# Counting products of a graph layer as two of 64 rows and 98 columns, one per destination tile

## What was changed

A counting product over 128 slots and 196 columns becomes two, over the 64 slots of one tile each and 98 columns; each writes the PSUM bank of its tile. The one-hots of high are 98 wide, and the second tile's indices are no longer raised, so that the stage before copies the two halves of the turned slots in one activation. The eviction reads the same 784 counts in another order.

```diff
@@ find_nodes, ScalarE
-            act.wait_ge(second_tile, 2)
             for d in range(DP):
                 act.wait_ge(turned, d + 1)
-                act.activation(turned_sb[:, d, 0, :], turned_ps[d % 2][:, 0, :], ACT.Copy)
-                act.activation(turned_sb[:, d, 1, :], turned_ps[d % 2][:, 1, :], ACT.Identity, bias=high_base[:, 0:1])\
-                    .then_inc(taken, 1)
+                act.activation(turned_sb[:, d, :, :], turned_ps[d % 2], ACT.Copy).then_inc(taken, 1)
@@ find_nodes, VectorE
-            dve.memset(high_base[0:SLOTS, :], 0.0).then_inc(second_tile, 1)
-            dve.memset(high_base[SLOTS:P, :], float(J)).then_inc(second_tile, 1)
@@ first_layer
-        high = sb("high", [P, HOTS, NBK // DUO, 2 * J, DUO], BF16)
+        high = sb("high", [P, HOTS, NBK // DUO, J, DUO], BF16)
@@ first_layer, VectorE
-                    dve.tensor_tensor(high[:, k % HOTS, :, :, :], ramp(0, 2 * J), ids(1, 2 * J), ALU.is_equal)\
+                    dve.tensor_tensor(high[:, k % HOTS, :, :, :], ramp(0, J), ids(1, J), ALU.is_equal)\
                         .then_inc(hot_ready, 1)
@@ first_layer, TensorE
                     for i in range(QUAD):
                         k, g = s // (NBK // QUAD) % HOTS, s % (NBK // QUAD)
-                        to = count[s % 2][:, i // 2, (i % 2) * 2 * J:(i % 2 + 1) * 2 * J]
-                        mm = pe.matmul(to, low[:, k, 2 * g + i // 2, :, i % 2], high[:, k, 2 * g + i // 2, :, i % 2], start=True, stop=True)
+                        for half in range(2):
+                            r = slice(half * SLOTS, (half + 1) * SLOTS)
+                            mm = pe.matmul(count[s % 2][:, half, i * J:(i + 1) * J], low[r, k, 2 * g + i // 2, :, i % 2],
+                                           high[r, k, 2 * g + i // 2, :, i % 2], start=True, stop=True)
                     mm.then_inc(counted, 1)
@@ first_layer, ScalarE
-                    to = win[:, h.b, :, :, s * QUAD:(s + 1) * QUAD].bitcast(FP8).rearrange("p h j (b n) -> p (h j) b n", b=2)
-                    act.activation(to, count[s % 2][:, :, 0:4 * J].rearrange("p b (n v) -> p v b n", n=2),
-                                   ACT.Copy, saturate=True).then_inc(taken, 1)
+                    act.activation(win[:, h.b, :, :, s * QUAD:(s + 1) * QUAD].bitcast(FP8),
+                                   count[s % 2][:, :, 0:4 * J].rearrange("p h (n j) -> p h j n", n=QUAD), ACT.Copy, saturate=True).then_inc(taken, 1)
```

More of the change, by code:

```diff
@@ L481, in find_nodes @@
         real = sb("real", [P, 1])
-        high_base = sb("high_base", [P, 1])
         x0 = sb("x0", [P, 2, JG, C])
@@ L501, in find_nodes @@
         spans, spans_in = sem("spans"), sem("spans_in")
-        x_clear, x_split, second_tile = sem("x_clear"), sem("x_split"), sem("second_tile")
+        x_clear, x_split = sem("x_clear"), sem("x_split")
         flagged, row_seen, row_used = (sem(n) for n in ("flagged", "row_seen", "row_used"))
```

## The program it belongs to

```python
def _lightgcn_layer(x, src, dst, num_nodes):
    msgs = x[src]
    summed = jax.ops.segment_sum(msgs, dst, num_segments=num_nodes)
    counts = jax.ops.segment_sum(jnp.ones((src.shape[0],), x.dtype), dst, num_segments=num_nodes)
    denom = jnp.maximum(counts, 1.0)
    return summed / denom[:, None]

for _ in range(3):
    x = _lightgcn_layer(x, src, dst, n)
# then: x = layernorm(x_in + x); a second network with MLPs on the nodes and edges; another layernorm
```

## Baseline

| | |
|---|---|
| time, median of 3 runs (lowest, highest) | 7463.73 us (7456.66, 7471.12) |
| the profiled execution: its time, its span | 7472.29 us, 7467.3 us |
| busy over the span: PE, PEld, DVE, ACT, POOL | 79%, 66%, 47%, 39%, 71% |
| busy in 600 to 800 us (layer one): PE, PEld, DVE, ACT, POOL | 196.68, 193.43, 181.81, 179.66, 142.97 of 200 us |

### One profiled run, no edit

How to read it: one execution, slowest core, us unless ns; L and a number is a source line. 1 busy time by engine, 2 the same in 40 slices (tenths; PEclk the granted TensorE clock), 3 DMA queues, 4 the chain that set the end, 5 groups by cost and what they waited for, 6 DMA issues and landing times. The chain is left out here.

```text
span 7467.3 us, 219875 instructions
## 1 busy us (share of the span) xinstructions
PE 5909.5 (79%) x80448; PEld 4948.2 (66%) x80850; DVE 3541.9 (47%) x7644; ACT 2894.4 (39%) x5496; POOL 5281.5 (71%) x5110
## 2 busy tenths in 40 slices
PE   2299999989999999957777777777777776777775
PEld 2199999989999999935555555555555554555554
DVE  6599988942222444433344444444444444444443
ACT  0288888830000111113443343343433343433333
POOL 5777766647776666647777777777777777777774
PEclk7599999999999999968888888888888888888887
DMA  5243334356665666635555555555555555555553
GB/s 145 80 146 140 134 142 142 134 192 229 216 225 208 211 210 212 205 92 137 142 142 143 146 144 142 145 143 143 141 147 142 142 144 143 143 142 146 142 143 95
DMA packets 647214, 1149.76 MB, mean 154 GB/s; under 512 B 396855, under 2 KB 455415, under 8 KB 628868
## 3 DMA queue, kind: packets, MB, share of 16 engines
q0 software_dynamic: 214304, 516.42, 27.7%
q1 hardware_dynamic: 416718, 589.89, 24.2%
q10 hardware_dynamic: 15142, 28.94, 1.3%
HBM read 926.86 MB, written 207.91 MB: 152 GB/s over the span
## 5 line engine op out<-in xcount | busy, mean ns | idle before, releaser
L1729 POOL DMA_INDIRECT edge_rows<-node_table,edge_et x3224 | 3146.5, 976 | 984.5 <-issue 947.8
L838 POOL DMA_INDIRECT two_rows<-x_parts,src_at x1120 | 1092.5, 975 | 568.4 <-issue 357.7
L1256 PE MATMUL two_acc<-x_parts,two_win 128*128 128x192 bf16 x16072 | 1393.2, 248 | 28.6 <-DMA two_win<-adjacency 17.4
L1256 PEld LDWEIGHTS two_acc<-x_parts,two_win 128*128 128x128 fp8e4 x16072 | 1349.9, 99 | 41.2 <-issue 30.0
L1923 DVE TENSOR_TENSOR edge_zx<-edge_zp,edge_rows 128x512 f32<-128x512 f32 x403 | 278.9, 692 | 1833.0 <-ACT edge_z L1828 1785.4
L1757 PE MATMUL edge_mp<-edge_h,edge_W 128*128 128x512 f32 x1612 | 1141.1, 847 | 0.0
L1018 ACT ACTIVATE one_win<-one_count 128x784 fp8e4<-128x784 f32 x1312 | 1073.9, 824 | 138.1 <-PE one_count L979 67.3
L1815 ACT ACTIVATE edge_yc<-edge_rows 128x512 f32<-128x512 f32 x403 | 254.1, 630 | 2196.5 <-DMA edge_rows<-node_table,edge_et 2196.5
L838 POOL DMA_INDIRECT one_rows<-x_parts,src_at x560 | 827.2, 1477 | 344.5 <-PE one_edge_acc L1042 181.6
L1789 PE MATMUL edge_seg<-edge_seg,edge_edge_now 128*1 128x66 f32 x6448 | 292.9, 228 | 802.4 <-ACT edge_seg L1844 800.3
L965 PE MATMUL one_acc<-x_parts,one_win 128*128 128x192 bf16 x8036 | 857.8, 245 | 0.5 <-ACT one_win L1018 0.5
(11 more groups left out here) (326 smaller groups left out, 10621.6 us busy)
## 6 DMA issues: line engine op xcount, KB each, us to landing
two_win<-adjacency SPq DMA_DIRECT2D x82, 3136.0 KB
adjacency<-one_win SPq DMA_DIRECT2D x41, 3136.0 KB
edge_near<-near_ids SPq DMA_DIRECT2D x403, 192.0 KB
edge_rows<-node_table,edge_et POOLq DMA_INDIRECT x3224
node_sums<-edge_seg SPq DMA_DIRECT2D x806, 33.0 KB
two_rows<-x_parts,src_at POOLq DMA_INDIRECT x1120
edge_yd<-y_parts SPq DMA_DIRECT2D x806, 12.0 KB
node_table<-two_row SPq DMA_DIRECT2D x49, 260.0 KB
```

Source lines behind the costliest of these rows:

```text
L838: pool.indirect_dma_start(rows[:, b % 2, e, :], None, XP.rearrange("p (j c) -> (p j) c", c=3 * C), bass.IndirectOffsetOnAxis(ap=src_at[:, ...
L1256: mm = pe.matmul(acc[b][:, half * 3 * C:(half + 1) * 3 * C], win[:, b, half, j, :].bitcast(FP8), now[:, j, :], start=(j == 0), stop=(j == ...
L1729: pool.indirect_dma_start(rows[:, h.b, t, :], None, T5, bass.IndirectOffsetOnAxis(ap=et[:, h.b, 0, t:t + 1].bitcast(I32), axis=0))\
```

## Timing with the edit

The kernel now needs 0.83% more time.

The changed kernel took 7527.41 us (median of 9 runs, 7514.02 to 7535.73) against 7465.29 us before (median of 10 runs beside them): ratio 1.0083, 95% interval 1.0073 to 1.0093, so 62 us slower.

A forecast was written before the change was run, and what follows sets the result against it. TensorE was taken to bound layer one, barely. Two changes a step at 0.20 to 0.30 us against 0.16 us saved gave 50 to 180 us over 1,312 steps, likeliest +56: 7520 us, range 7370 to 7680.

The forecast's parts named there:

- TensorE is the bound, barely: Layer one: TensorE sets the pace, busy 196.68 of 200 us, about 0.91 us per step of four counting products.
- ScalarE close behind at 0.84 us: Layer one's eviction: it moves the same 784 elements, so 0.84 us each stays its floor.
- halved one-hots are worth nothing: VectorE's upper one-hots, 1783 ns per four steps, are halved; TensorE doesn't wait for VectorE, so nothing was counted.
- the products side by side save 0.16 us a step: Layer one's counting products: two halves of 98 columns run together, taking 0.17 us a step, not 0.33.
- a change of tiling costs 0.10 to 0.15 us: Layer one, TensorE: each switch between full and 64-row products loses this time, twice a step 0.20 to 0.30 us.
- The sum: Layer one: change costs less the saving, 0.04 to 0.14 us more a step, over 1,312 steps 50 to 180 us.
- the stage before ends 2 us earlier: Stage before layer one: the single activation is worth some 2 us at its end.
- The case for faster: Layer one: 64-row products don't stop the array, ScalarE sets the pace at 0.84 us, 7372 us; chance of faster 0.38.
- The case for more than 7650 us: Layer one: the halves run one after the other and changes cost as much; no chance of its own, slower 0.54.

## Afterwards

### Why the prediction was right

The change made the kernel 62 us slower (7527.41 against 7465.29 us). The main cause: TensorE bounds layer one, and in 1,200 of its 1,312 steps it now goes from products over 128 rows to products over 64 rows and back. This pair of changes costs 0.21 us a step, and running the two halves side by side gives back 0.16 us. The kernels that show it, with the median step at full clock (a step with seven full products, 621 to 638 of them in each trace, from the start of one counting block to the next):

| kernel | time, us | step, ns |
|---|---|---|
| before: four counting products a step, 128 rows, 196 columns | 7468.20 | 926 |
| before, with one product of 64 rows and one column more in each step | 7729.12 | 1139 |
| changed, but with eight products over all 128 rows, 98 columns | 7498.08 | 946 |
| changed, but with both halves from rows 0 to 63 | 7789.44 | 1157 |
| changed: eight products of 64 rows, 98 columns, two halves | 7527.41 | 979 |
| changed, with a full product moved between the counting products (two changes more) | 7786.63 | 1184 |

The cost of a pair of changes is seen three times: 213 ns from one short product added to the kernel before, 205 ns from two more changes with the same instructions, and 211 ns from taking products that cannot overlap from 128 to 64 rows. The gain from running side by side is 178 ns (1157 less 979), and against the kernel before it is less the 20 ns that eight short products cost over four long ones: 158 ns. So the first of these costs, from a kernel without any of the change, less this gain gives 55 ns a step, beside 53 measured. The times alone would put the gain at 262 us, 0.20 us a step, but the run with both halves from the same rows had 72 us of the stage at a granted clock of 0.50, and the changed kernel 24 us; 26 of the 262 us lie in those steps. What inside the engine takes the time at a change isn't shown.

Point by point:

- That TensorE is the bound, barely, and ScalarE close behind at 0.84 us: right. TensorE stayed busy for 196.10 of 200 us in a stretch of the stage, the eviction stayed at 824 ns, and ScalarE's idle time grew by 64 us (138.1 to 201.9), about the loss.
- That halved one-hots are worth nothing: right. The upper one-hot fell from 1783 to 970 ns, 267 us of VectorE's time, and its wait for the counting products rose from 66.1 us to 349.0 us. The counting loads waited for the one-hots for 19.2 us before and 17.1 us after.
- That the products side by side save 0.16 us a step: right in mechanism and in size, 0.16 us. The products start 3 to 4 ns apart in pairs, 22 ns apart on average, where they stand 48 ns apart when forced onto the same rows. The size came out by two terms that the prediction did not have and that cancel: side by side is worth 0.18 us, and eight short products cost 0.02 us more than four long ones.
- That a change of tiling costs 0.10 to 0.15 us: right at its low end. Two cost 0.21 us. Both ways show it: from a full product to the next counting product it is 178 ns between starts and not 82, and from the last counting product to the full one 135 ns and not the 45 of the kernel with eight products over 128 rows. The figure was read from one gap of 0.16 us in another stage, ahead of the weight load of a one-row fp32 matmul (its own load, where the prediction speaks of the next one). That such a gap carries over to 64-row bf16 products was not known then, and a chance of 0.38 for faster said so; that the likeliest value was put at the low end was in part luck.
- The sum was 0.04 us a step, 52 us, put at +56, at the low end of 50 to 180 us; measured were 0.05 us a step and 62 us. Two things that the sum left out also nearly cancel, which is luck: 9.5 us gained in the steps without full products between, and 8 us lost around pauses of TensorE and at a granted clock of 0.50 behind them.
- That the stage before ends 2 us earlier: right; the first counting load, which opens layer one, comes at 344.6 instead of 346.6 us.
- The case for faster was that 64-row products do not stop the array, with 7372 us; the three costs above rule it out. The case for more than 7650 us was that the halves run one after the other and the changes cost as much. The kernel with both halves from the same rows is that case, and it took 7789.44 us. How the kernel would do with fewer changes per step was not tried; PSUM has room for the counts of two steps only.

The Trainium skill, page "TensorEngine Tiling (Array Packing)", section "Key Properties", states that "Changing tiling mode (not just tile) drains the TensorE", and that different tiles can load and multiply in parallel. The traces here agree with both: 0.21 us for a change and its return, and 22 against 48 ns between starts. The Trainium skill, page "TensorE: Matmul & The Clock Gate", section "Back-to-back issue gap", gives about 81 ns for a product of 128 columns in a stream with weight loads, and N / 2.4 + 2.5 ns, 43 ns at 98 columns, for an isolated one. With eight products over all 128 rows, 98 columns took 46 ns in a stream with a load for each, and the full products, 192 columns, took 82 ns in every kernel; so the second figure is the one that the measurement bears out here.

### What to carry to other kernels

Where products of few rows run side by side between products over all rows, count by the block and not by the product: set what one uninterrupted block saves against 0.21 us for going to the other tiling and back. Here a block of eight products saved 0.16 us and lost. An estimate from the same numbers, not tried: blocks of twice the length would save 0.32 us against the same 0.21, as long as the eviction, 824 ns a step, does not become the limit. Before shortening an engine's work, look at which engine its consumer waits for: 267 us less of VectorE's time went into waiting for TensorE. And before a difference between two kernels is put down to an edit, compare their granted clocks: of 262 us between two kernels here, 26 us lay in steps touched by a granted clock of 0.50.

### What the runs showed of the hardware

- The cost of a change sits on both sides. From a product over 128 rows to the next over 64 rows it was 178 ns between starts (82 between two full ones), and from 64 to 128 rows 135 ns (45 where both use 128 rows and 98 columns). A single full product between two blocks of 64-row products held TensorE for 0.19 us, against 0.08 us among its like.
- Two products of 64 rows in different halves of the array start 3 to 4 ns apart, the next two some 50 ns later.
- In a stream, a product with its own weight load took 46 ns at 98 columns and 128 rows, and (0.51 - 0.249) / 3 = 87 ns at 196: columns at the full clock of 2.4 GHz (41 and 82 ns) and about 5 ns each. Splitting four products in two by columns cost 0.02 us a step, which is these 5 ns for each added product.
- GpSimd's gathers of layer one became shorter though nothing of them was changed: 1477 ns before, 1172 ns after, while VectorE's busy share of a stretch of 200 us fell from 181.81 to 132.70 us. GpSimd only waited longer for TensorE (407.3 against 181.6 us), and layer one got no shorter by it. Over all six kernels the gather's mean falls with VectorE's busy time in 400 to 900 us: 1477 ns at 457 us, 1268 at 377, 1230 at 348, 1172 at 340, 1140 and 1119 at 278 and 279. That is a pattern and not a test of the cause.
